# Second block's projections between the first block's units, and an identity warm-up on TensorE

## The diff under test

- The second block's x is loaded to a buffer of its own right behind the first; its statistics, layer norm and transposes go into the first block's front.
- In the first block's units TensorE also runs the second block's gate logits (at unit 0), projections 0 to 5 (one each in units 1 to 6), the natural gates (unit 2) and the q/k transposes (units 3 to 6). ScalarE and VectorE take the matching steps into their unit loops. Behind the units come projections 6 to 11, mixed with the first block's last transposes, output projection and second norm.
- Two blocks are now live at once, so the first block's k and transposed q/k, the second block's v, its q and its gate rows get buffers of their own.
- `WARM` = 36 matmuls of the identity by itself run on TensorE as soon as the identity is made.
- The first MLP weights (tiles 0 and 1) are loaded once the second block's v projections are done, into the four regular slots; the reload of the output-gate weights in later blocks moves from the last MLP tile to the first tile of the next pass.

```diff
+WARM = 36
...
+        def pj_bank(at, n):
+            return ACC[2 + n % 2] if here(at, SECOND) and n < 2 * NB else AB[n % 2]
...
@@ sync
-            wait(sp, vec_ln, FIRST, 0, f"xn{NB - 1}")
-            load_mlp(0)
             wait(sp, vec_xT, FIRST, NB - 1, "lo")
             store_xt(1, XH[1])
+            sp.wait_ge(st_vo, 64)
+            wait(sp, pe_v, SECOND, NB - 1)
+            for m in (0, 1):
+                load_mlp(m)
             wait(sp, vec_x1, FIRST, NB - 1, "x1")
             sp.dma_start(rows_of(x1_rows, 0), XN[0][:]).then_inc(st_x1, 16)
-            sp.wait_ge(mlp_lo[1], 1)
-            load_mlp(1)
-            sp.wait_ge(st_vo, 64)
             wait(sp, pe_o, SECOND, NB - 1)
-            for m in (2, 3, 4):
+            for m in (2, 3):
                 load_mlp(m)
@@ tensor
+            for n in range(WARM):
+                pe.matmul(GB[:, 0:P], ident[:], ident[:], start=True, stop=True)
             for i in range(NB):
                 x_T(PRE, i, XN[0])
             front(FIRST)
@@
             for u in range(UNITS):
                 if u + 1 < UNITS:
                     unit_1(FIRST, u + 1)
+                if u == 0:
+                    gates(SECOND)
+                elif u < 7:
+                    proj(SECOND, u - 1)
+                if u == 2:
+                    natural(SECOND)
+                if 3 <= u < 7:
+                    q_k_T(SECOND, u - 3)
                 unit_2(FIRST, u)
                 unit_3(FIRST, u)
                 if u in (3, 5, 7):
                     ho_T(FIRST, u // 2 - 1)
-                if u in (4, 5):
-                    for i in (0, 1):
-                        x_T(FIRST, 2 * (u - 4) + i, xn_first)
-
-            front(SECOND)
+            proj(SECOND, 6)
+            proj(SECOND, 7)
+            gate_rows(SECOND)
+            ho_T(FIRST, NB - 1)
+            proj(SECOND, 8)
+            for i in range(NB):
+                out_proj(FIRST, i)
+            proj(SECOND, 9)
+            for i in range(NB):
+                h2_T(FIRST, i)
+            factors(SECOND)
+            proj(SECOND, 10)
+            proj(SECOND, 11)
             tiles(SECOND)
@@ tensor, front
+                    if n == 6 and here(at, FIRST):
+                        x_T(FIRST, 0, xn_first)
+                        x_T(FIRST, 1, xn_first)
+                factors(at)
+                if here(at, FIRST):
+                    x_T(FIRST, 2, xn_first)
+                    x_T(FIRST, 3, xn_first)
@@ scalar
             for i in range(NB):
                 act.dma_start(XN[0][:, i, :], x[i * P:(i + 1) * P, :]).then_inc(ld_first[i], 16)
+            act.dma_start(xn_first, x[TOK:2 * TOK, :].rearrange("(i p) n -> p i n", p=P)).then_inc(ld_x[1], 16)
@@ scalar, units_first
                 for u in range(UNITS):
                     unit(FIRST, u)
                     if u + 2 < UNITS:
                         qbd_(FIRST, u + 2)
-                    if u == 0:
-                        act.wait_ge(pool_w, 2)
-                        act.dma_start(x_raw, x[TOK:2 * TOK, :].rearrange("(i p) n -> p i n", p=P)).then_inc(ld_x[1], 16)
                     if u in (4, 6):
                         ho_T(FIRST, u // 2 - 2)
-                    if u in (5, 6):
-                        for i in (0, 1):
-                            x_T(FIRST, 2 * (u - 5) + i)
+                    if u == 1:
+                        logits(at)
+                    if u == 2:
+                        qk(at, 0)
+                    if u == 3:
+                        qk(at, 1)
+                        gate_logs(at)
+                    if u in (4, 5, 6, 7):
+                        qkT_(at, u - 4)
+                    if u in (4, 5):
+                        qk(at, u - 2)
+                    if u in (6, 7):
+                        v(at, u - 6)
@@ vector, units_first
-                    if u == 1:
-                        ln_stats(at, x_raw, 1, 16)
                     if u == 2:
-                        ln_square(at)
-                    if u == 3:
-                        ln_apply(at, xn_first, 1, x_raw)
+                        gate_sums(SECOND)
                     if u in (4, 6):
                         ho_T(at, u // 2 - 2)
-                    if u in (5, 6):
-                        for i in (0, 1):
-                            x_T(at, 2 * (u - 5) + i)
                 norm_1(at, NB - 1)
                 ho_T(at, NB - 2)
                 norm_2(at, NB - 1)
                 wait(dve, vec_norm, at, NB - 1, "gated")
                 for i in range(NB):
                     dve.tensor_copy(XN[1][:, i, :], xn_first[:, i, :]).then_inc(vec_copy, 1)
+                ho_T(at, NB - 1)
+                gate_maxima(SECOND)
+                x1_(at, 0)
+                gate_factors(SECOND)
+                for i in range(1, NB):
+                    x1_(at, i)
+                for i in range(NB):
+                    h2_(at, i)
+...
+                row_factors(SECOND)
+                for i in range(NB):
+                    open_gate(SECOND, i)
@@ vector, ahead of front(FIRST)
+            ln_stats(FIRST, xn_first, 1, 16)
             front(FIRST)
```

More of the change, by code:

```diff
@@ L172, in program @@
             pass
-        with nc.sbuf_tensor("raw_mlp", [P, 4, 3 * D], f32) as raw_mlp:
+        with nc.sbuf_tensor("raw_mlp", [P, 4, 4 * D], f32) as raw_mlp:
             pass
@@ L188, in program @@
         hm = sb("hm", [P, TOK])
+        with nc.sbuf_tensor("kn_first", [P, NB, H * DQ], f32) as kn_first:
+            pass
         HH = [sb(f"hidden_{s}", [P, TOK], f32r) for s in ("hi", "lo")]
@@ L275, in program @@
         ld_dn = [sem(f"ld_dn{i}") for i in range(2)]
-        ld_mlp = [sem(f"ld_mlp{i}") for i in range(5)]
+        ld_mlp = [sem(f"ld_mlp{i}") for i in range(4)]
         mlp_hi = [sem(f"mlp_hi_{s}") for s in ("gu", "dn")]
@@ L600, in tiles @@
                             store_dn(t - 1)
-                        if 2 <= t and t + 3 < NM:
+                        if 1 <= t and t + 3 < NM:
                             load_mlp(t + 3)
@@ L749, in proj @@
                     wait(pe, act_o, at, n - 2 - 2 * NB)
-                split(AB[n % 2][:], [pair(XH[at[1]], S_, k, toks(i)) for k in range(KT)],
+                split(pj_bank(at, n)[:], [pair(XH[at[1]], S_, k, toks(i)) for k in range(KT)],
                       [(w_part(0, kind)[:, k, :], w_part(1, kind)[:, k, :]) for k in range(KT)])\
@@ L764, in q_k_T @@
                     tiles_left(pe, MLP.gated, at)
[L765 to L768, removed]
+                transposes(GB, [qn(at, i)[:, g * P:(g + 1) * P] for g in range(G)]
+                           + [kn_(at)[:, i, g * P:(g + 1) * P] for g in range(G)], pe_qkT)
             def unit_1(at, u):
@@ L793, in unit_1 @@
                     wait(pe, vec_unit, at, u - 1, "update")
-                pe.matmul(pick(at, u, B, ACC[1])[:], qkT[:, 1, g, toks(j)], pick(at, u, qbd, qbd2)[:, :, :], start=True, stop=True)\
+                pe.matmul(pick(at, u, B, ACC[1])[:], qkT_of(at)[:, 1, g, toks(j)], pick(at, u, qbd, qbd2)[:, :, :], start=True, stop=True)\
                     .then_inc(pe_unit.sem, 1)
@@ L820, in ho_T @@
                     wait(pe, vec_unit, at, min(2 * i + 2, UNITS - 1), "heads")
-                elif i and i < NB - 1:
+                elif i == 0:
+                    wait(pe, vec_rows, SECOND, 0, "summed")
+                elif i < NB - 1:
                     wait(pe, vec_hoT, at, i - 1, "lo")
+                else:
+                    wait(pe, act_qkT, SECOND, NB - 1, "k")
                 f = hn[:, :, :].rearrange("p h d -> p (h d)")
@@ L913, in down, with gates @@
                 mm.then_inc(of.down.sem, 1)
-            def front(at):
+            def gates(at):
                 if here(at, FIRST):
@@ L923, in front, with natural @@
                 mm.then_inc(pe_gates.sem, 1)
[L924 to L927, removed]
+            def natural(at):
                 wait(pe, act_gates, at, 0, "logits")
@@ L948, in front, with factors @@
                 mm.then_inc(pe_gates.sem, 1)
[L949 to L956, removed]
+            def factors(at):
                 wait(pe, act_gates, at, 0, "exps")
@@ L967, in front @@
                 mm.then_inc(pe_gates.sem, 1)
+            def front(at):
+                gates(at)
+                if not here(at, FIRST):
+                    pe.wait_ge(mlp_lo[1], NM)
+                    down(MLP, previous(previous(at)), NM - 1, NM - 1)
+                proj(at, 0)
+                natural(at)
+                proj(at, 1)
+                q_k_T(at, 0)
+                proj(at, 2)
+                q_k_T(at, 1)
+                proj(at, 3)
+                gate_rows(at)
+                q_k_T(at, 2)
+                proj(at, 4)
+                q_k_T(at, 3)
+                for n in range(5, 9):
+                    proj(at, n)
+                    if n == 6 and here(at, FIRST):
[5 more added lines that the diff above has]
+                    x_T(FIRST, 3, xn_first)
```

(224 more changed lines are left out.)

245 lines of the change are left out of this document (79 added, 166 removed).

## What the kernel has to compute

```python
xn = layernorm(x)
h_in = rmsnorm(xn, norm1_w)
q, k, v, o_pre = h_in @ wq, h_in @ wk, h_in @ wv, h_in @ w_og          # 8 heads, dqk 32, dv 64
i_pre = soft_cap(h_in @ w_ig + b_ig); f_pre = soft_cap(h_in @ w_fg + b_fg)
Fcum = cumsum(log_sigmoid(f_pre))
Dmat = where(causal, Fcum[:, None] - Fcum[None, :] + i_pre[None, :], -inf)
m = max(Dmat, -1); C = (q @ k.T) / sqrt(32) * exp(Dmat - m)
h = (C / maximum(abs(sum(C)), exp(-m))) @ v
x1 = xn + (sigmoid(o_pre) * rmsnorm_heads(h) * mh_w) @ w_out
h2 = rmsnorm(x1, norm2_w)
attn = x1 + (silu(h2 @ w_gate) * (h2 @ w_up)) @ w_down                 # FF 2048
ghost = (silu(xn @ lut[gate_idx].T) * (xn @ lut[up_idx].T)) @ lut[down_idx].T   # INTER 1376
out = x + attn + ghost
```

## Where the time went without the edit

| | us |
|---|---|
| time before, median of 3 | 2504.74 (2503.79 to 2504.97) |
| the profiled execution's own time | 2502.98 |
| its span | 2501.1 |
| TensorE busy (PE) | 2425.6, 97% |
| VectorE busy (DVE) | 1255.8, 50% |
| ScalarE busy (ACT) | 915.5, 37% |
| GpSimd busy (POOL) | 611.8, 24% |

### Its profile

One profiled execution on the slowest core, in us unless ns is written; L12 is line 12 of the kernel. 1 busy time (PEld: TensorE's weight loads), 2 busy tenths in 40 slices (PEclk: granted clock), 3 DMA queues, 4 the chain that ended last, 5 costly groups with the idle time before them and its releaser, 6 DMA issues.

```text
span 2501.1 us, 33077 instructions
## 1 busy us (share of the span) xinstructions
PE 2425.6 (97%) x11376; PEld 1953.9 (78%) x11376; DVE 1255.8 (50%) x2209; ACT 915.5 (37%) x1683; POOL 611.8 (24%) x498
## 2 busy tenths in 40 slices
PE   7699999999999999999999999999999999999999
PEld 5477787787777777777777777878888888888887
DVE  5766635774675566467466657744222222222222
ACT  5243235445444444545353554554111111111111
POOL 2326442321322222122123213222111111111111
PEclk9699999999999999999999999999999999999999
DMA  4126572564456256445534734676768767867865
GB/s 157 59 70 234 205 295 98 177 217 168 154 195 241 106 176 230 162 155 194 216 135 164 272 129 150 213 290 223 262 242 288 269 239 272 284 236 261 288 220 200
DMA packets 115657, 509.39 MB, mean 204 GB/s; under 512 B 11136, under 2 KB 11136, under 8 KB 80160
## 3 DMA queue, kind: packets, MB, share of 16 engines
q1 hardware_dynamic: 109344, 495.94, 55.7%
q10 hardware_dynamic: 6144, 11.27, 1.4%
HBM read 419.48 MB, written 87.69 MB: 203 GB/s over the span
## 4 chain that ended last, share of the span: by engine, by line
PE 86%; DVE 8%; issue 2%; ACT 2%; DMA 1%; POOL 1%; DVEq 0%; SPq 0%; ACTq 0%; POOLq 0%
PE gate_bank L721 21%; PE up_bank L721 21%; PE acc L909 14%; PE bank_a L721 7%; PE acc L912 7%; PE bank_b L721 7%; PE bank_b L794 2%; PE bank_a L805 2%; DVE look_w L1486 1%; PE bank_b L802 1%; PE bank_a L756 1%; PE gate_bank L756 1%; ACT look_w L1135 1%; DVE hn L1712 1%; DVE st L1392 1%
## 5 line engine op out<-in xcount | busy, mean ns | idle before, releaser
L721 PE MATMUL up_bank<-act_hi,gud 128*128 128x512 f32 x1728 | 591.8, 403 | 0.0
L721 PE MATMUL gate_bank<-act_hi,gud 128*128 128x512 f32 x1728 | 576.2, 394 | 6.8 <-DMA gud<-mlp_parts 4.8
L1958 POOL TENSOR_TENSOR hidden_lo<-hm,hidden_hi 128x512 fp32r<-128x512 f32 x216 | 282.1, 1306 | 1145.4 <-ACT hidden_hi L1061 1145.4
L909 PE MATMUL acc<-gud,hidden_hi 128*128 128x512 f32 x1728 | 437.1, 395 | 0.9 <-ACT hidden_hi L1061 0.9
L1491 DVE SCALAR_TENSOR_TENSOR th<-th,gate_bank 128x512 f32<-128x512 f32 x216 | 147.9, 685 | 521.5 <-ACT th L1056 521.5
L1061 ACT ACTIVATE hidden_hi<-hm 128x512 fp32r<-128x512 f32 x216 | 135.9, 629 | 695.6 <-PE acc L912 684.7
L721 PEld LDWEIGHTS up_bank<-act_hi,gud 128*128 128x128 f32 x1728 | 324.6, 188 | 81.0 <-issue 13.5
L721 PEld LDWEIGHTS gate_bank<-act_hi,gud 128*128 128x128 f32 x1728 | 325.3, 188 | 79.7 <-DMA gud<-mlp_parts 5.2
L909 PEld LDWEIGHTS acc<-gud,hidden_hi 128*128 128x128 f32 x1728 | 320.0, 189 | 67.8 <-issue 3.5
L721 PE MATMUL up_bank<-act_lo,gud 128*128 128x512 f32 x864 | 337.7, 391 | 0.0
L721 PE MATMUL gate_bank<-act_lo,gud 128*128 128x512 f32 x864 | 337.6, 391 | 0.0
(11 more groups left out here) (286 smaller groups left out, 2979.2 us busy)
## 6 DMA issues: line engine op xcount, KB each, us to landing
gud<-mlp_parts SPq DMA_DIRECT2D x112, 1024.0 KB, 5.0
gud<-ghost_parts SPq DMA_DIRECT2D x88, 1024.0 KB, 5.3
gud<-mlp_parts SPq DMA_DIRECT2D x112, 512.0 KB, 3.7
gud<-ghost_parts SPq DMA_DIRECT2D x88, 512.0 KB, 4.2
ghost_parts<-look_w SPq DMA_DIRECT2D x35, 512.0 KB, 3.4
mlp_parts<-gud SPq DMA_DIRECT2D x16, 1024.0 KB, 3.9
vo_w_hi<-vo_parts SPq DMA_DIRECT2D x14, 1024.0 KB, 6.4
vo_w_lo<-vo_parts SPq DMA_DIRECT2D x14, 1024.0 KB, 9.4
```

Of the source, the lines that this page charges most:

```text
L721: mm = pe.matmul(dst, l[a], r[c], start=first and k == 0 and n == 0, stop=last and k == len(lhs) - 1 and n == 2)
L909: pe.matmul(ACC[i][:], HH[0][:, toks(i)], W3[:, z, 2, n, :], start=t == 0 and n == 0, stop=False)
L1958: pool.tensor_tensor(HH[1][:], hm[:], HH[0][:].bitcast(f32), ALU.subtract).then_inc(of.low.sem, 1)
```

## Expected

TensorE was taken to bound the kernel over most of its span, with time to win only in the start-up. Terms -16.4 - 5 + 3, about -19, became -21 us with a small gain in the units: 2483.5 us, between 2473 and 2494.

## Timing with the edit

Run time stayed within half a per cent, down by 0.37%.

| | before | after |
|---|---|---|
| time, median us (10 runs each) | 2504.97 (2502.78 to 2508.15) | 2496.19 (2489.67 to 2498.95) |
| ratio after / before | | 0.9963, 95% interval 0.9954 to 0.9972 |
| profiled execution, us | 2502.98 | 2495.28 |
| its span, us | 2501.1 | 2493.1 |

A forecast was written before the change was run, and what follows sets the result against it.

The forecast's parts named there:

- -16.4 - 5 + 3: Second front behind the units: six projections leave (16.4 us), logits, q/k transposes and natural gates leave (5), new waits come (3).
- a small gain in the units: First block's eight units: an unsized gain added to a sum of about -19 us to reach -21 us.
- The stretch behind the units loses 16.4 us of projections and 5 us of logits and transposes, and gets 3 us of new waits: about 18.: Second block's front behind the units: moved TensorE work shortens it, block one's exposed serial end adds waits; sum about -19 us.
- the 3 us for the serial end of the first block: Shorter second front exposes block one's last norm, gate scans, residual and second norm: an estimated 3 us of new waits.
- The first front comes out even: four more transposes and a competing load against the warm-up.: First front: four x transposes more and the second x's DMA competition eat what the warm-up multiplications give; no net size.
- In the units gain and loss cancel, with at best 2 us left.: Eight units: lighter VectorE chain (about 5 us) and better clock (some 6) against some 11 us of interleaved work; net nothing.
- 11 less 6 for a better clock, so 5, were forecast: Units: projections, logits and even units put some 11 us on the chain; a better TensorE clock returns some 6 us.
- Steady blocks keep their order.: Blocks after the start-up: order unchanged, with no term in the sum.

## Review

### Why the prediction was wrong

The prediction had the direction right and the size wrong: 8.8 us faster, not 21, and 2496.2 us lies outside its range of 2473 to 2494. The main cause of the measured gain is a part of the change that it gave no term. Moving the reload of the output-gate weights away from the last MLP tile of a pass accounts for most of it: with that move alone undone the kernel took 2503.1 us, 6.9 more than with the whole change. Before, SyncE waited 6.4 us for a store at the end of the last pass, then issued the reload (two loads of 1 MB that nothing used any more), and only then the next MLP weights, and TensorE stood still for 4.8 us. At the end of an earlier pass SyncE waited just as long (6.5 us) and TensorE did not, as it had a block's front to do; behind the last pass no front follows. The change issues the MLP weights first and leaves that last reload out. All the rest of the change brought the first MLP tile forward by 5.9 us in the profiled executions (178.94 to 173.03), and part of that was lost again later.

The sum itself, -16.4 - 5 + 3, is 18.4 us; what the forecast of 21 has above it rests on "a small gain in the units" that was not worked out. Point by point:

- *The stretch behind the units loses 16.4 us of projections and 5 us of logits and transposes, and gets 3 us of new waits: about 18.* It lost 13.0 (54.5 to 41.5 us). The six projections and the small work left it, as forecast. The step that failed here is the 3 us for the serial end of the first block: measured against the 21.4 us of work that left, the new waits and the slower clock cost about 8. VectorE has 34.6 us to do in 41.5, where it had 34.9 in 54.5. TensorE idled 3.57 us for the residual and second norm and then ran at a granted clock of 0.52 over the next 10 us. With that idle time filled by useless multiplications the clock stayed at 1.00 and the part from the transposes to the first MLP tile took 8.26 instead of 12.75 us. With a projection put into it instead, the tile came at 169.6 instead of 173.0 us, and waited there for VectorE. On the idle time, the Trainium skill, page "TensorE: Matmul & The Clock Gate", section "HAM oscillation — how this bites in real kernels", warns of idle gaps that put the array back to half rate; by that, the trace agrees (0.52 behind 3.57 us).
- *The first front comes out even: four more transposes and a competing load against the warm-up.* This failed too: start and first front took 5.8 us more. The second x's 1 MB, issued ahead of the weights, made the 32 KB of gate weights land 7.1 instead of 3.4 us after their issue. VectorE takes its work in order and held the first layer norm behind them: first projection at 25.59 instead of 21.76 us. With that load issued behind the gate weights it was back at 21.96 us and the kernel took 2492.8 us. The four transposes and what hangs on them cost another 2.0 us. The warm-up brought nothing: without it the kernel took 2496.4 us against 2496.2, since TensorE idled for 2.33, 2.96 and 1.91 us between it and the gate logits, which started 0.43 us apart with and without it. The stage was set to zero with none of its parts sized.
- *In the units gain and loss cancel, with at best 2 us left.* 64.9 to 66.2 us: the net was 1 to 3 us off, but the parts were not: two errors of 4 and 5 us cancelled, which is luck. With the second x's preparation taken out and nothing put in, the units took 56.0 us, 8.9 less (5 were forecast); with the six projections, logits and transposes put in, 10.2 more than that (11 less 6 for a better clock, so 5, were forecast). The clock did rise, from 0.71 to 0.88, and a unit's pair of score matmuls went from 1.71 to 1.02 us. But about 21 us of TensorE work (the forecast's 16.4 + 5) went in, and it stands in TensorE's queue ahead of the units' own matmuls. So interleaving, its effect behind the units counted, won 3.7 us to the first MLP tile.
- *Steady blocks keep their order.* This is the step that failed at the place of the main gain. TensorE's order stayed, SyncE's did not: its reload moved, and the end of the last pass and what follows became 5.8 us shorter. The passes themselves became longer. The stretch from one of SyncE's last weight stores of the second block to its reload in the middle of the last pass (345.2 to 1414.5 us before) took 1069.3 us before and 1070.7 with only the second x's preparation moved, and 1072.2 to 1076.2 us in the six kernels that have the whole change or most of it (1072.6 with the reload put back, so the reload isn't what sets them apart). TensorE's idle time at the two jumps back of the loop, where it waited for nothing the profile shows, was 5.8 and 5.9 us in the first two and 6.0 to 7.2 in the six; the granted clock over 25 us around a jump was 0.93 to 1.00 in the two and 0.86 to 1.00 in the six. This is one profiled execution each, and no run isolated it: the 2 to 7 us are seen, their cause stays open.

As a sum of the profiled executions: +3.8 and +2.0 at the start, +1.3 in the units, -13.0 behind them, +0.8 in the second block's MLP tiles, +2.9 in the passes, and -5.8 at the end of the last pass and behind it, where the wait is gone and the low clock behind it too (0.83 instead of 1.00 from 1650 to 1660 us); together -8.0, the difference between the spans.

### What to carry to other kernels

Work put into idle time of an in-order engine pays only as far as nothing ready stands behind it: here some 21 us of matmuls were moved into a stretch that by itself had some 20 us of idle time (56.0 us long, TensorE busy for 36.1), lengthened it by 10.2 us and shortened the other by 13.8. Shortening a stretch also uncovers the second engine in it, so add up each engine's work there first: here 34.6 us on VectorE stood behind a TensorE stretch of 54.5, and showed when it shrank to 41.5. And read the small lines of a diff at the place where they act: a reload moved, and left out once where nothing used it, gave more than the rewrite of the start; and a load of 1 MB issued early took 3.8 us back through a transfer of 32 KB.

### What the runs showed of the hardware

- A 32 KB load landed 3.4 us after its issue, and 7.1 us with 1 MB issued 1 us earlier on another engine's queue (6.1 to 7.5 us over six kernels).
- Behind one and the same idle time of 3.6 us, the same instructions took 10.06, 10.07, 12.72 and 12.75 us in profiled executions of four kernels that are alike there: how fast the clock comes back varies by nearly 3 us. Over ten executions of the changed kernel the mean granted clock was 0.988 in the slowest (2498.95 us) and 0.992 in the fastest (2489.67 us). A comparison of this size has to count with some microseconds from the clock alone.
- 36 multiplications of the 128 x 128 identity in float32 are 72 records of the trace and took 10.24 us: 6.0 us the first half, 4.2 the second. The x transposes 2.33 us behind them still ran at the quicker pace (0.66 us for four), those behind another 2.96 us of idle time at the slower one again (1.09 us).
